# A quantised feed-forward: transposes of the low halves of rounded words, half of the copies on VectorE, and a new order of the steps

**Profiler page.** How to read it: one execution, slowest core, us unless ns; L and a number is a source line. 1 busy time by engine, 2 the same in 40 slices (tenths; PEclk the granted TensorE clock), 3 DMA queues, 4 the chain that set the end, 5 groups by cost and what they waited for, 6 DMA issues and landing times. The chain is left out here.

```text
span 1998.2 us, 40957 instructions
## 1 busy us (share of the span) xinstructions
PE 1701.9 (85%) x11429; PEld 926.2 (46%) x11492; DVE 1460.3 (73%) x1947; ACT 1399.3 (70%) x2893; POOL 932.2 (47%) x1376
## 2 busy tenths in 40 slices
PE   6999999999992899999999999998047777777775
PEld 4877777777772333333333333332023333333332
DVE  3555555555552888888888888885559999999985
ACT  4555555555551577777777777875359999999995
POOL 3556656665663222232323222231646666666653
PEclk9999999999996799999999999996568888888887
DMA  3333343344334553444444344442233322333311
GB/s 122 89 114 106 115 126 108 109 119 126 105 107 122 133 156 103 111 110 106 104 110 116 101 110 104 116 119 89 92 98 95 103 94 94 94 95 103 110 50 37
DMA packets 118564, 210.99 MB, mean 106 GB/s; under 512 B 32097, under 2 KB 34689, under 8 KB 116737
## 3 DMA queue, kind: packets, MB, share of 16 engines
q1 hardware_dynamic: 110338, 209.51, 36.6%
q0 software_dynamic: 8192, 1.07, 0.3%
HBM read 133.41 MB, written 76.02 MB: 105 GB/s over the span
## 5 line engine op out<-in xcount | busy, mean ns | idle before, releaser
L924 DVE TENSOR_REDUCE b_smax<-b_m 128x2 f32<-128x1024 f32 x512 | 602.7, 1221 | 111.2 <-PE b_m L979 109.3
L899 ACT ACTIVATE b_prob<-b_e 128x512 f32<-128x512 f32 x1024 | 528.1, 601 | 139.3 <-PE b_e L1015 139.1
L1015 PE MATMUL b_e<-b_xs,b_cs 50*128 50x512 f32 x1024 | 361.1, 481 | 17.9 <-DMA b_xs<-b_max_part 4.5
L1015 PEld LDWEIGHTS b_e<-b_xs,b_cs 50*128 50x128 f32 x1024 | 144.9, 188 | 306.2 <-ACT b_prob L899 271.0
L1000 PE MATMUL b_av<-b_prob,b_vT 128*32 128x512 f32 x2048 | 280.3, 621 | 0.0
L979 PE MATMUL b_m<-b_cs,b_xs 48*128 48x512 f32 x1024 | 236.8, 435 | 36.2 <-DMA b_gamma<-in_gamma 30.1
L1765 PE MATMUL c_y_ps<-c_w,c_hqT 128*128 128x512 bf16 x511 | 185.2, 543 | 59.4 <-ACT c_hqT L1461 59.4
L850 POOL TENSOR_SCALAR b_max_part<-b_neg_max 16x128 fp32r<-16x128 f32 x64 | 18.6, 291 | 462.9 <-ACT b_neg_max L890 462.9
L360 ACT ACTIVATE a_prob<-a_bank,a_neg_max 128x128 f32<-128x128 f32 x512 | 180.0, 388 | 54.5 <-DVE a_neg_max L440 54.5
L860 POOL DMA_DIRECT2D b_xs<-b_max_part x256 | 136.6, 539 | 43.8 <-POOL b_max_part L853 36.9
L979 PEld LDWEIGHTS b_m<-b_cs,b_xs 48*128 48x128 f32 x1024 | 118.2, 191 | 74.0 <-POOL b_vT L828 30.5
(11 more groups left out here) (148 smaller groups left out, 3314.4 us busy)
## 6 DMA issues: line engine op xcount, KB each, us to landing
scratch_c_part<-a_c_part SPq DMA_DIRECT2D x64, 256.0 KB
scratch_x_part<-a_x_part SPq DMA_DIRECT2D x64, 256.0 KB
b_xs<-scratch_x_part SPq DMA_DIRECT2D x128, 128.0 KB, 3.0
b_cs<-scratch_c_part SPq DMA_DIRECT2D x128, 128.0 KB, 3.0
scratch_heads<-b_heads SPq DMA_DIRECT2D x64, 256.0 KB, 2.5
a_xT<-in_xT SPq DMA_DIRECT2D x32, 256.0 KB, 5.2
a_c_in<-in_ctx SPq DMA_DIRECT2D x32, 256.0 KB, 2.6
a_x<-in_x SPq DMA_DIRECT2D x32, 256.0 KB, 5.3
```

Source lines behind the costliest of these rows:

```text
L899: act.activation(prob[k % 8][:, :], e_ps[bank_of(k)][:, :], ACT.Exp, scale=0.25).then_inc(exp_done, 1)
L924: dve.tensor_reduce(smax[g][:, :, j, qc], m_ps[u % 2][:, :, :], AX.X, ALU.max, negate=True).then_inc(max_done, 1)
L1015: pe.matmul(e_ps[bank_of(2 * u + e)][:, :], cs[p][g][half(e), j, lc * P:(lc + 1) * P], xs[p][g][half(e), j, :], start=True, stop=True).the ...
```

**Timings so far.**

- median of 3 runs: 1999.87 us
- profiled execution: its time, span: 2000.14 us, 1998.2 us
- busy over the span: TensorE, VectorE, ScalarE, GpSimd: 85%, 73%, 70%, 47%
- granted clock of TensorE, mean over the span: 0.908
- feed-forward, 1700 to 1900 us: busy TensorE, VectorE, ScalarE, GpSimd: 148.00, 191.00, 187.59, 132.04 us
- granted clock there: 0.82

**Reference program.**

```python
def act_quant(x):
    scale = 127.0 / clip(max(abs(x), axis=-1), 1e-05)
    return clip(round(x * scale), -128.0, 127.0) / scale

def bitlinear158(x, w, b):               # weight_quant: -1, 0 or 1, times a scale
    return act_quant(rms_norm(x)) @ weight_quant(w).T + b

h = silu(bitlinear158(x, w1, b1))        # 512 -> 2048
h = gelu(h)
h = layer_norm(h, ln_g, ln_b)
y = bitlinear158(h, w2, b2)              # 2048 -> 512
x = layernorm(x + y)
```

**Modification.** A float of `ROUND + LOW + q` with LOW = 16384 keeps the integer 16384 + q in the low 16 bits of its word. The kernel after rounds with `ROUND + LOW` and writes no bf16 copy: TensorE transposes the low halves of the rounded words (every second 16-bit element, seen as bf16), and the copy out of PSUM reads them as 16-bit integers and takes 16384 off. ScalarE copies the first group of h so, VectorE the second (with the upper clip of 127; ScalarE's copies have none). Rounded h goes to a buffer of its own, `h_rnd`. The order of functions in the steps is new on all engines, and the up product, silu, gelu, the transposes of h and the down product act on a block one step earlier than before.

```diff
+LOW = 16384.0
...
+        h_low = h_rnd[:, :].bitcast(BF16)
+        x2_low = x2_rnd[:, :].bitcast(BF16)
...
-                if on(2):
-                    sp.wait_ge(x2_done, t - 1)
-                    sp.dma_start(rows(scratch["x2"], t - 2), x2[:, :]).then_inc(x2_st, 16)
+                if on(1):
+                    sp.wait_ge(x2_done, t - 0)
+                    sp.dma_start(rows(scratch["x2"], t - 1), x2[:, :]).then_inc(x2_st, 16)
...
@@ -1385,21 +1392,10 @@
             def step(t, on):
                 if on(2):
-                    x2_var(t - 2)
-                    x2_power(t - 2)
-                if on(8):
-                    y_variance(t - 8)
-                    final_power(t - 8)
+                    x2_mean_square(t - 2)
+                    up_power(t - 2)
                 if on(3):
                     undo_scale(t - 3)
-                if on(2):
-                    x2_ratio(t - 2)
-                    x2_mean_square(t - 2)
-                if on(6):
-                    h_mean_square(t - 6)
-                    down_power(t - 6)
-                if on(2):
-                    up_power(t - 2)
                 if on(1):
                     scale_heads(t - 1)
                 if on(5):
@@ -1416,19 +1412,32 @@
                     move_scale(t - 2)
                 if on(5):
                     mid_power(t - 5)
-
-            pool.wait_ge(pool_const, 3)
+                if on(7):
+                    y_variance(t - 7)
+                if on(1):
+                    x2_var(t - 1)
+                    x2_power(t - 1)
+                if on(5):
+                    h_mean_square(t - 5)
+                if on(7):
+                    final_power(t - 7)
+                if on(5):
+                    down_power(t - 5)
+                if on(1):
+                    x2_ratio(t - 1)
+
+            pool.wait_ge(pool_const, 5)
             def matrices(t):
                 if t < 2:
                     for c in range(KC):
                         unshift(t, c)
-            pipeline(pool, NB, 8, step, also=matrices)
+            pipeline(pool, NB, 7, step, also=matrices)
         @block.scalar
         def _(act):
-            act.wait_ge(pool_const, 3)
+            act.wait_ge(pool_const, 5)
             def scale(m, c):
@@ -1449,17 +1458,16 @@
                 act.wait_ge(undqT_tr, b + 1)
                 if later(b):
                     act.wait_ge(h_done, b)
-                act.activation(xqT[:, :, :], xqT_half.rearrange("p (c n) -> p c n", c=KC), ACT.Copy).then_inc(
-                    xqT_done, 1)
+                act.activation(xqT[:, :, :], xqT_half.bitcast(I16).rearrange("p (c n) -> p c n", c=KC),
+                               ACT.Identity, bias=neg_low[:, 0:1]).then_inc(xqT_done, 1)
                 act.activation(undqT[:, :], undqT_ps, ACT.Copy).then_inc(xqT_done, 1)
             def hq_transposed(b):
-                for g in range(2):
-                    act.wait_ge(hqT_tr, 2 * b + 1 + g)
-                    if g == 0 and later(b):
-                        act.wait_ge(y_ps_done, b)
-                    act.activation(hqT[:, 8 * g:8 * g + 8, :], hqT_ps[g][:, :].rearrange("p (c n) -> p c n", c=8),
-                                   ACT.Copy).then_inc(hqT_done, 1)
+                act.wait_ge(hqT_tr, 2 * b + 1)
+                if later(b):
+                    act.wait_ge(y_ps_done, b)
+                act.activation(hqT[:, 0:8, :], hqT_ps[0][:, :].bitcast(I16).rearrange("p (c n) -> p c n", c=8),
+                               ACT.Identity, bias=neg_low[:, 0:1]).then_inc(hqT_act, 1)
             def silu(b):
                 act.wait_ge(h_done, b + 1)
@@ -1485,24 +1493,26 @@
             def round_h(b):
                 act.wait_ge(dn_scales, 3 * b + 3)
-                act.activation(h_ln[:, :], h_ln[:, :], ACT.Identity, bias=magic[:, 0:1],
-                               scale=dn_q[:, 0:1]).then_inc(rounded, 1)
+                if later(b):
+                    act.wait_ge(hqT_tr, 2 * b)
+                act.activation(h_rnd[:, :], h_ln[:, :], ACT.Identity, bias=magic_low[:, 0:1],
+                               scale=dn_q[:, 0:1]).then_inc(hq_done, 1)
             def step(t, on):
-                if on(7):
-                    hq_transposed(t - 7)
-                if on(5):
-                    silu(t - 5)
-                if on(6):
-                    h_ln_square(t - 6)
-                if on(5):
-                    gelu(t - 5)
                 if on(6):
                     round_h(t - 6)
                 if on(5):
                     h_square(t - 5)
+                if on(6):
+                    hq_transposed(t - 6)
                 if on(3):
                     xq_transposed(t - 3)
+                if on(4):
+                    silu(t - 4)
+                if on(5):
+                    h_ln_square(t - 5)
+                if on(4):
+                    gelu(t - 4)
             for c in range(KC):
                 scale(0, c)
...
@@ -1543,11 +1553,12 @@
                 dve.sem_inc(dve_passed, 1)
                 dve.bn_aggr(up_mv[:, :], up_bn[:, :]).then_inc(up_stat, 1)
-            def quantise_h(b):
-                dve.wait_ge(rounded, b + 1)
-                if later(b):
-                    dve.wait_ge(hqT_tr, 2 * b)
-                dve.tensor_scalar(hq[:, :], h_ln[:, :], ROUND, 127.0, ALU.subtract, ALU.min).then_inc(hq_done, 1)
+            def hq_transposed(b):
+                dve.wait_ge(hqT_tr, 2 * b + 2)
+                if later(b):
+                    dve.wait_ge(y_ps_done, b)
+                dve.tensor_scalar(hqT[:, 8:16, :], hqT_ps[1][:, :].bitcast(I16).rearrange("p (c n) -> p c n", c=8),
+                                  LOW, 127.0, ALU.subtract, ALU.min).then_inc(hqT_dve, 1)
             def gain(b):
                 dve.wait_ge(mid_neg_done, b + 1)
...
@@ -1616,11 +1627,9 @@
             def quantise_x2(b):
                 dve.wait_ge(up_scales, 4 * b + 4)
-                dve.tensor_scalar(xq_f[:, :], x2[:, :], up_q[:, 0:1], ROUND, ALU.mult, ALU.add).then_inc(xq_done, 1)
-                dve.wait_ge(xq_done, 2 * b + 1)
                 if later(b):
                     dve.wait_ge(xqT_tr, b)
-                dve.tensor_scalar(xq[:, :], xq_f[:, :], ROUND, 127.0, ALU.subtract, ALU.min).then_inc(xq_done, 1)
+                dve.tensor_scalar(x2_rnd[:, :], x2[:, :], up_q[:, 0:1], ROUND + LOW, ALU.mult, ALU.add).then_inc(xq_done, 1)
             def y_stats(b):
                 if later(b):
...
@@ -1673,37 +1682,37 @@
                                   ALU.mult).then_inc(result_done, 1)
             def step(t, on):
-                if on(6):
-                    h_max(t - 6)
-                if on(2):
-                    x2_norm(t - 2)
-                if on(7):
-                    down_scale(t - 7)
                 if on(8):
                     final_norm(t - 8)
-                if on(2):
-                    x2_max(t - 2)
                 if on(6):
                     h_scales(t - 6)
                 if on(2):
-                    x2_scales(t - 2)
+                    x2_max(t - 2)
                 if on(7):
                     down(t - 7)
                 if on(2):
-                    quantise_x2(t - 2)
+                    x2_scales(t - 2)
+                if on(7):
+                    y_stats(t - 7)
                 if on(1):
                     add_x1(t - 1)
+                if on(5):
+                    gain(t - 5)
+                if on(1):
+                    x2_stats(t - 1)
                 if on(6):
-                    quantise_h(t - 6)
+                    hq_transposed(t - 6)
+                if on(5):
+                    offset(t - 5)
+                if on(2):
+                    quantise_x2(t - 2)
+                if on(6):
+                    down_scale(t - 6)
                     add_b2(t - 6)
                 if on(1):
-                    x2_stats(t - 1)
+                    x2_norm(t - 1)
                 if on(5):
-                    gain(t - 5)
-                if on(7):
-                    y_stats(t - 7)
-                if on(5):
-                    offset(t - 5)
+                    h_max(t - 5)
             mean(0)
             mean(1)
@@ -1724,18 +1733,18 @@
             def transpose_h(b, g):
                 pe.wait_ge(hq_done, b + 1)
                 if later(b):
-                    pe.wait_ge(hqT_done, 2 * b - 1 + g)
+                    pe.wait_ge((hqT_act, hqT_dve)[g], b)
                 for c in range(8):
                     at = (8 * g + c) * P
-                    last = pe.transpose(hqT_ps[g][:, c * P:(c + 1) * P], hq[:, at:at + P], ident_b[:, :])
+                    last = pe.transpose(hqT_ps[g][:, c * P:(c + 1) * P], h_low[:, 2 * at:2 * (at + P):2], ident_b[:, :])
                 last.then_inc(hqT_tr, 1)
             def transpose_x2(b):
-                pe.wait_ge(xq_done, 2 * b + 2)
+                pe.wait_ge(xq_done, b + 1)
                 if later(b):
```

(41 more changed lines are left out.)

**Estimate beforehand.** VectorE was taken to become the bound: 15.2 - 1.66 + 1.25 = 14.8 us of work plus 0.5 us of gaps, a 15.3 us step. Saving 0.6 us over 32 blocks takes 19 us off 2000: 1980 us, between 1967 and 1993.

**Outcome.** New time over old: 0.9837, so faster.

The kernel after takes 1966.47 us (median of 4 runs, 1965.52 to 1967.15) against 1999.74 us before on the same chip: ratio 0.9837, 95% interval 0.982 to 0.9854, or 33 us less. The forecast was 1980 us.

What follows compares the result with a forecast made beforehand.

Steps and rivals of the forecast that it cites:

- Two engines fill the step, and both get relief: Feed-forward step of 15.91 us: ScalarE works 14.9 us and loses 0.95; VectorE works 15.2 us and loses 1.23 and 0.43.
- ScalarE's relief: Feed-forward step: one of ScalarE's two hqT copies goes, 0.95 us, leaving about 14.0 us of work.
- The copy on VectorE at 1.25 us: Feed-forward step: VectorE gains one hqT copy of 1,024 elements out of PSUM, estimated at 1.2 to 1.3 us.
- closes no loop between the engines that is longer than VectorE's own list: Feed-forward: silu runs one step earlier without a longer loop; ScalarE's offset wait, about 1 us, fits into its slack.
- A step of 15.3 us: Feed-forward: VectorE's 14.8 us of work plus some 0.5 us of small gaps gives a step of about 15.3 us.
- Start held by the weights, drain as long as before: Ends of the feed-forward: weight preparation holds the first steps and the drain stays about as long; no gain counted.
- GpSimd's tiny operations as the way to slower: Feed-forward: tiny operations taking 2.12 us beside long VectorE passes could give 16.4 us steps, 2016 us; slower had chance 0.07.
- The forecast of 19 us: Whole feed-forward: 32 blocks at 0.6 us less each, 19 us off 2000 us.

**Why the direction was right and the size too small.**

The main cause of the gain is the work that the new operations take off VectorE and ScalarE in every step of the feed-forward. Put alone into the old order they bring the step from 15.91 to 14.75 us and the kernel to 1959.06 us, against 2001.47 us before (ratio 0.9809, 0.9772 to 0.9846). The new order alone brings nothing: 2003.5 us, ratio 1.0013 (0.9995 to 1.0032). In the kernel after (1966.47 us against 1999.74, ratio 0.9837) the order even takes 0.56 us of each step back, and gains 5 us at the start. What takes it back is one wait for a store: with the store moved in the queue's list, and the order kept, the feed-forward takes 538.66 us, against 556.60 in the kernel after and 549.11 with the new operations in the old order.

- **Two engines fill the step, and both get relief: right.** Without the passes that write xq and hq, and with both copies on ScalarE, the old order ran at 15.18 us a step, ScalarE without a gap. With one copy on VectorE it ran at 14.75 us, VectorE without a wait for another engine. ScalarE's relief was forecast too large: it has 14.4 us of work in a step of the kernel after, not 14.0, among other things because each of its copies that is left takes 0.10 us longer than before (1.10 against 1.00 us, 0.67 against 0.58). It still waits 0.91 us a step, so it does not bound the step.
- **The copy on VectorE at 1.25 us: the mis-sized term.** It was scaled from a pass that reads 512 elements of 32 bits out of PSUM (0.75 us). The copy of 1,024 16-bit integers to bf16 took 0.69 us, 0.56 less. VectorE's list without the wait for the store is 14.5 us long, not 14.8 plus 0.5 of gaps; the other 0.2 us are not traced to a row. The Trainium skill, page VectorE: DVE Perf Modes, section What auto-detection actually checks, says that the engine takes a mode with two elements a cycle if every tensor is 16-bit with step 1; this copy's trace agrees, with 0.67 ns an element against 1.46 ns of the 32-bit pass. That pass reads a second tensor too, so the runs don't show which of the two differences made the estimate too high.
- **The new order "closes no loop between the engines that is longer than VectorE's own list": wrong.** The loop is 15.31 us long, VectorE's own list 14.5. It runs through the DMA queue. The store of a finished result stands behind the store of x2 in the queue's list, and the new order makes x2 late in VectorE's step. From the end of x2_norm to the next final_norm are 2.98 us, and VectorE waits 0.79 us in each step. With the store of the result moved ahead of that of x2, and nothing else, the kernel took 1946.3 us (ratio 0.9742, 0.9705 to 0.978) and a step 14.68 us. Only TensorE, ScalarE, VectorE and GpSimd had been followed through the new lists, not the queue's.
- **A step of 15.3 us: right in number by luck, as errors cancel.** The copy was 0.56 us cheaper than the estimate and the rest of VectorE's list 0.2 us shorter, and the wait for the store cost 0.79 us that was not in the sum. The reason given, that VectorE's own list bounds the step, was wrong.
- **Start held by the weights, drain as long as before: the step that lost 14 us.** From the first rounding to the first silu the kernel after needs 55.04 us, before 61.07. This is the order's doing: alone it brought 54.74 us, the new operations alone 60.18. x2 is made a step earlier and the up product and silu act on a block one step sooner. The first five steps gain 6.6 us, not 5 x 0.6 = 3.0, because no result is stored yet, so the ring isn't closed and they run at 13.0 to 14.8 us; with the new operations in the old order, where no ring is, the same stretch is as short (70.90 against 70.74 us). The last seven steps and the end gain 5.2 and 3.5 us, the end mostly as each of its shorter steps has fewer passes: with the new operations alone it gains 3.1 us, with the order alone 0.6.
- **GpSimd's tiny operations as the way to slower: did not come, but the mechanism is real.** In the full steps of the kernel after VectorE waits nowhere for GpSimd. With both copies back on ScalarE one of the tiny operations, 0.19 us long in the kernel after, took 2.35 us beside a long VectorE pass; VectorE then waited 0.61 us ahead of x2_norm and 0.32 us in another place, and a step was 15.75 us.

The forecast of 19 us was thus right for the full steps (18.3 us), by luck, and left out 14.2 us at start and end.

**What to carry to other kernels.**

When the order of a software pipeline is changed, follow the DMA queue's list like that of an engine: a store that is ready, but stands behind one that waits for a later pass, frees its buffer late and can close a ring around the whole step (0.79 us of 15.31 here; moving three lines took 17.9 us off the feed-forward). Test operations and order apart: here the operations held more than the whole gain, and the order cost as much as it brought until the store was moved. Where an integer is in the low half of a rounded word, taking the offset off in a copy that is needed anyway saves the pass that would convert it.

**What the runs showed of the hardware that was not expected.**

- A VectorE `tensor_scalar` from PSUM, 1,024 16-bit integers a partition to bf16, took 0.69 us; 2,048 elements from 32-bit to bf16 in SBUF took 1.23 us, which is less per element (0.60 against 0.67 ns), and 512 32-bit elements from PSUM with a second tensor 0.75 us.
- ScalarE's copy of a group of the same size took 1.10 us as Identity with a bias on int16, and 1.00 us as Copy on bf16 before; for 512 elements 0.67 against 0.58 us. The runs don't tell whether the type, the function or the bias operand costs this tenth.
- Transposes of every second 16-bit element of 32-bit words took no longer than those of dense bf16: 16 of them 1.06 us in both kernels where the granted clock was 1.00 (2.4 GHz). Sixteen dense ones in the new order alone took 1.89 us in a stretch at a granted clock of 0.50 (1.2 GHz).
